# Cross attention, causal attention and a mixture of experts in one kernel: new lists of stages for each engine

## The edit

The list of every engine is in another order. Weight splits stand singly between the stages of the first rounds; the loads are issued in another order, the first eight weights early and the other eight in the loop's round 1. There are six stage buffers for weights where there were five, two for `u` where there were three, and seven for `x1` where there were eight. The banks of some stages change with the order. Waits that another wait in the new order already covers are left out, and some are added (`mask`, `c_cols`, `c_pick`). The work on the tiles is the same.

```diff
-W_STAGES = 5
+W_STAGES = 6
-U_SLOTS = 3
-X1_SLOTS = 8
+U_SLOTS = 2
+X1_SLOTS = 7
+WEIGHTS_FIRST = 8
-LATER = (("Av", "Ak", "Aq", "Ao", "Bk", "Bq"), ("Bv", "Bo", "E0", "E1", "E2"), ("E3", "E4", "E5", "E6", "E7"))
...
 # SyncE: the loads
+            load_tile(0)
+            load_tile(1)
+            load_weight(SPLITS[0])
+            load_weight(SPLITS[1])
+            load_x(2)
+            load_weight(SPLITS[2])
...
-            load_x(0)
-            for m in SPLITS[:3]:
-                load_weight(m)
...
+                if r == 1:
+                    for m in SPLITS[WEIGHTS_FIRST:]:
+                        load_weight(m)
...
 # TensorE
             for r in rounds:
-                subtract_max("B", 2 * r - 4)
+                gate(2 * r - 6)
                 project_v_b(2 * r - 4)
-                gate(2 * r - 6)
...
-                u_transposed(2 * r - 5)
                 o_transposed("B", 2 * r - 4)
                 attend("A", 2 * r - 1)
+                u_transposed(2 * r - 5)
...
+                project_q_a(r)
                 project_v_b(2 * r - 3)
+                expert_pair(0, 2 * r - 5)
                 transpose_gates(2 * r - 5)
-                project_q_a(r)
-                expert_pair(0, 2 * r - 5)
                 scores("A", 2 * r)
+                attend("B", 2 * r - 3)
                 expert_bias_sum(2 * r - 5)
-                attend("B", 2 * r - 3)
...
                 expert_pair(2, 2 * r - 5)
+                project_k_b(r - 1)
                 expert_pair(3, 2 * r - 5)
-                project_k_b(r - 1)
                 project_q_b(r - 1)
...
+                subtract_max("B", 2 * r - 2)
...
 # ScalarE
             for r in rounds:
+                if r == 4:
+                    split_high("E6")
+                    split_high("E7")
+                seed_scores_t(2 * r - 6)
                 raw_values("B", 2 * r - 9)
+                if r == 3:
+                    split_high("Ao")
+                    split_high("Bk")
...
-                later(r)
+                if r == 2:
+                    split_high("Ak")
+                    split_high("Av")
                 high_part_of_pair("x_t", xn_t, "xn", ("A_q_mm",), 2 * r - 4)
...
-                seed_scores_t(2 * r - 4)
...
 # VectorE: a round of the list now begins about half a round later, so the tile numbers move too
-                later(r)
-                low_part_of_pair("x_t", xn_t, "xn", 2 * r - 2)
...
+                if r == 0:
+                    split_low("Ak")
+                    split_low("Av")
+                low_part_of_pair("x_t", xn_t, "xn", 2 * r)
...
+                if r == 1:
+                    split_low("Ao")
+                    split_low("Bk")
+                    split_low("Bq")
+                    split_low("Bv")
...
+                if r == 2:
+                    split_low("E0")
+                    split_low("E1")
+                    split_low("E2")
...
 # GpSimd
-                context_parts(2 * r)
                 finish(2 * r - 9)
-                if r == 0:
+                if r == 1:
                     key_bias("A")
                     key_bias("B")
                     make_picks()
```

More of the change, by code:

```diff
@@ L32 @@
 PAIR_SLOTS = 2
-W_STAGES = 5
+W_STAGES = 6
 Y_SLOTS = 4
-U_SLOTS = 3
-X1_SLOTS = 8
-SPLITS = ("Av", "Ak", "Aq", "Ao", "Bk", "Bq", "Bv", "Bo",
+U_SLOTS = 2
+X1_SLOTS = 7
+WEIGHTS_FIRST = 8
+SPLITS = ("Ak", "Av", "Aq", "Ao", "Bk", "Bq", "Bv", "Bo",
           "E0", "E1", "E2", "E3", "E4", "E5", "E6", "E7")
 SPLIT_AT = {name: n for n, name in enumerate(SPLITS)}
-LATER = (("Av", "Ak", "Aq", "Ao", "Bk", "Bq"), ("Bv", "Bo", "E0", "E1", "E2"), ("E3", "E4", "E5", "E6", "E7"))
 WORK_USES = (
+    ("gate", 0, 3, 3, (("logits", 1, 1),)),
     ("B_v", 0, 1, 2, (("B_v", 1, 1),)),
-    ("gate", 0, 3, 3, (("logits", 1, 1),)),
     ("A_out", 0, 0, 1, (("A_res", 1, 1),)),
-    ("x_t", 0, 1, 0, (("xn_b", 1, 1),)),
-    ("B_out", 1, 3, 3, (("B_res", 1, 1),)),
+    ("x_t", 0, 3, 0, (("xn_b", 1, 1),)),
+    ("B_out", 1, 1, 3, (("B_res", 1, 1),)),
     ("B_values", 0, 2, 2, (("B_or", 1, 1),)),
@@ L63 @@
     ("pair3", 0, 3, 3, (("moe", 9, 9),)),
-    ("u_t", 1, 1, 3, (("u_t_b", 1, 1),)),
     ("B_o_t", 0, 2, 2, (("B_ot_b", 1, 1),)),
     ("A_values", 1, 0, 1, (("A_or", 1, 1),)),
+    ("u_t", 1, 1, 3, (("u_t_b", 1, 1),)),
     ("y_t", 1, 3, 2, (("y_t_b", 1, 1),)),
@@ L71 @@
     ("A_v", 0, 1, 0, (("A_v", 1, 1),)),
-    ("B_max_t", 1, 1, 2, (("B_mt", 1, 1),)),
+    ("B_max_t", 1, 3, 2, (("B_mt", 1, 1),)),
     ("A_o_t", 1, 0, 1, (("A_ot_b", 1, 1),)),
[L74 to L78, removed]
+    ("x_t", 1, 1, 0, (("xn_b", 1, 1),)),
+    ("B_out", 0, 2, 2, (("B_res", 1, 1),)),
+    ("A_out", 1, 0, 1, (("A_res", 1, 1),)),
     ("A_q", None, 1, 0, (("A_qh", 2, 2),)),
+    ("B_v", 1, 3, 2, (("B_v", 1, 1),)),
     ("pair0", 1, 2, 3, (("moe", 9, 3),)),
+    ("gates_t", 1, 0, 3, (("gates_t_b", 1, 1),)),
+    ("B_values", 1, 3, 2, (("B_or", 1, 1),)),
     ("bias", 1, 0, 3, (("moe", 9, 1),)),
-    ("B_values", 1, 3, 2, (("B_or", 1, 1),)),
     ("pair1", 1, 1, 3, (("moe", 9, 5),)),
     ("A_max_t", 0, 0, 0, (("A_mt", 1, 1),)),
-    ("rope_t", 1, 2, 1, (("rope_t_b", 1, 1),)),
-    ("pair2", 1, 3, 3, (("moe", 9, 7),)),
-    ("pair3", 1, 0, 3, (("moe", 9, 9),)),
+    ("rope_t", 1, 3, 1, (("rope_t_b", 1, 1),)),
+    ("pair2", 1, 0, 3, (("moe", 9, 7),)),
     ("B_k", None, 1, 1, (("B_kh", 4, 4),)),
+    ("pair3", 1, 2, 3, (("moe", 9, 9),)),
     ("B_q", None, 0, 1, (("B_qh", 2, 2),)),
@@ L92 @@
     ("y_t", 0, 1, 1, (("y_t_b", 1, 1),)),
[L93 to L98, removed]
+    ("A_values", 0, 2, 0, (("A_or", 1, 1),)),
+    ("B_o_t", 1, 0, 2, (("B_ot_b", 1, 1),)),
+    ("A_v", 1, 1, 0, (("A_v", 1, 1),)),
+    ("A_normalise", 0, 2, 0, (("A_on", 1, 1),)),
+    ("B_max_t", 0, 1, 1, (("B_mt", 1, 1),)),
+    ("A_o_t", 0, 2, 0, (("A_ot_b", 1, 1),)),
 )
@@ L110 @@
     "ld_x0", "ld_x1", "ld_x2", "ld_x3", "ld_x4", "ld_x5", "ld_c0", "ld_c1", "ld_c2", "ld_c3", "ld_c4",
-    "ld_c5", "ld_w0", "ld_w1", "ld_w2", "ld_w3", "ld_w4", "ld_rows_A", "ld_cols", "ld_head",
+    "ld_c5", "ld_w0", "ld_w1", "ld_w2", "ld_w3", "ld_w4", "ld_w5", "ld_rows_A", "ld_cols",
     "ld_bo_A", "ld_rows_B", "ld_rows", "ld_gains", "store",
     "c_zero", "c_zero_bias", "c_ident", "c_dve", "c_ident_bf", "c_pick_zero", "c_pick",
-    "c_fold_A", "w_a", "w_b", "w_gate_a", "w_gate_b", "w_bias_a", "w_bias_b",
+    "c_fold_A", "w_a", "w_b", "w_gate_b", "w_bias_b",
     "st_A", "st_B", "st_1", "st_2", "mv_A", "mv_B", "mv_1", "mv_2", "ve_A", "ve_B", "ve_1", "ve_2", "rstd_A", "rstd_B",
@@ L121 @@
     "B_ot_a", "xn_b", "rope_t_b", "y_t_b", "u_t_b", "A_ot_b", "B_ot_b", "ctx_a", "ctx_b",
-    "A_k_mm", "A_v_mm", "A_q_mm", "B_q_mm", "B_k_mm", "B_v_mm", "A_o_mm", "B_o_mm",
+    "A_k_mm", "A_v_mm", "A_q_mm", "B_q_mm", "B_k_mm", "B_v_mm", "A_o_mm", "B_o_mm", "c_cols",
     "A_qh", "B_qh", "A_kh", "B_kh",
-    "A_seed", "B_seed", "A_seed_t", "A_s", "B_s", "A_max", "B_max", "A_nmh", "B_nmh", "A_nm", "B_nm", "A_mt_tp", "B_mt_tp",
+    "mask", "A_seed", "B_seed", "A_seed_t", "A_s", "B_s", "A_max", "B_max", "A_nmh", "B_nmh", "A_nm", "B_nm", "A_mt_tp", "B_mt_tp",
     "A_mt", "B_mt", "A_sm", "B_sm", "A_exp", "B_exp", "B_probs", "A_pv", "B_pv", "A_or", "B_or", "A_or_tp", "B_or_tp",
@@ L300, in slot_loads @@
             return 16 * (t // slots + 1)
-        def splits_before(r):
-            return sum(len(ms) for ms in LATER[:r])
         last_lag = 5
@@ L344, in store @@
                 sp.dma_start(out[t], y_out[:]).then_inc(sem["store"], 16)
+            load_tile(0)
[4 more added lines that the diff above has]
+            load_weight(SPLITS[2])
+            sp.dma_start(head_rows[:], dram["head_rows"]).then_inc(sem["ld_cols"], 16)
+            sp.dma_start(bias_cols[:], dram["bias_cols"]).then_inc(sem["ld_cols"], 16)
             for n, g in enumerate(("g_xattn", "g_ffn")):
                 load_row(gains[:, n:n + 1], dram[g], "ld_gains")
-            load_x(0)
-            for m in SPLITS[:3]:
-                load_weight(m)
-            sp.dma_start(bias_cols[:], dram["bias_cols"]).then_inc(sem["ld_cols"], 16)
             load_row(rows["bv_A"][:], row_src["bv_A"], "ld_rows_A")
-            load_mask(0)
-            sp.dma_start(head_rows[:], dram["head_rows"]).then_inc(sem["ld_head"], 16)
-            load_tile(1)
+            load_mask(2)
+            load_tile(3)
+            load_weight(SPLITS[3])
             load_row(rows["bo_A"][:], row_src["bo_A"], "ld_bo_A")
-            for m in SPLITS[3:W_STAGES]:
+            for m in SPLITS[4:W_STAGES]:
                 load_weight(m)
@@ L361, in sync_program @@
             load_row(rows["bv_B"][:], row_src["bv_B"], "ld_rows_B")
-            for t in range(2, 2):
-                load_tile(t)
+            for m in SPLITS[W_STAGES:WEIGHTS_FIRST]:
+                load_weight(m)
             for n in ("bo_B", "ln1_w", "ln1_b", "ln2_w", "ln2_b"):
@@ L371, in sync_program @@
             for r in rounds:
[L372 to L377, removed]
```

(224 more changed lines are left out.)

## The computation

```python
def block(x, ctx, mask, g_xattn, g_ffn, ...):                  # x, ctx: (32, 128, 256)
    x = x + tanh(g_xattn) * attention_A(layernorm(x), ctx, mask)    # 16 heads of 16, key mask
    y = layernorm(x)
    q, k = rope(y) @ Wq.T + bq, rope(y) @ Wk.T + bk                 # attention B, causal
    a = softmax(causal(q @ k.T / 4)) @ (y @ Wv.T + bv)
    u = layernorm(y + a @ Wo.T + bo) * ln1_w + ln1_b
    gates = softmax(u @ gate_w.T + gate_b)                          # the best 2 of 8 experts
    moe = sum(gate_e * (u @ expert_w[e].T + expert_b[e]) for e in top2)
    return x + tanh(g_ffn) * (layernorm(u + moe) * ln2_w + ln2_b)
```

## The kernel as it stood

| what | value |
|---|---|
| median of 3 runs | 881.77 us (881.32 to 884.08) |
| the profiled execution | 881.49 us, span 879.7 us |
| PE busy | 769.9 us (88%) |
| VectorE (DVE) busy | 667.9 us (76%) |
| ScalarE (ACT) busy | 563.0 us (64%) |
| GpSimd (POOL) busy | 474.7 us (54%) |
| DMA | 20.71 MB, mean 24 GB/s |

### Profiler output for the unedited kernel

The page is one execution under the profiler, slowest core; times in us unless marked ns, Lnnn a source line. Parts: engine busy times, 40 slices in busy tenths (PEclk is TensorE's granted clock), DMA queues, the critical chain, the costliest instruction groups (busy, mean ns, idle before and its releaser), DMA issues.

```text
span 879.7 us, 23929 instructions
## 1 busy us (share of the span) xinstructions
PE 769.9 (88%) x9348; PEld 618.6 (70%) x9348; DVE 667.9 (76%) x1908; ACT 563.0 (64%) x1268; POOL 474.7 (54%) x854
## 2 busy tenths in 40 slices
PE   0456777999999999999999999999999999998894
PEld 0335656777877778777777787777877877766673
DVE  3344364978888887979797888888797978788665
ACT  2535676776767677777677686767777767764310
POOL 4423234476656566565657665656656565555344
PEclk9999889999999999999999999999999999999877
DMA  7300000000010100000000001010000000000000
GB/s 210 123 15 15 15 15 15 16 15 28 2 35 8 33 10 15 27 16 28 16 27 15 28 1 35 8 34 8 16 27 8 8 8 8 8 8 7 7 7 18
DMA packets 33568, 20.71 MB, mean 24 GB/s; under 512 B 11672, under 2 KB 33456, under 8 KB 33456
## 3 DMA queue, kind: packets, MB, share of 16 engines
q1 hardware_dynamic: 33456, 19.19, 7.5%
HBM read 14.99 MB, written 4.19 MB: 22 GB/s over the span
## 4 chain that ended last, share of the span: by engine, by line
PE 52%; ACT 28%; DVE 13%; issue 3%; SPq 2%; POOL 1%; DMA 1%; POOLq 0%; DVEq 0%
PE bank L394 25%; PE bank L510 8%; ACT bank L715 7%; PE bank L529 7%; DVE neg_max_A L938 5%; ACT bank L724 5%; ACT probs_A L762 4%; ACT probs_B L762 4%; ACT k_heads_B L745 4%; PE bank L548 3%; PE bank L566 3%; DVE moe L1047 2%; PE bank L578 2%; PE bank L538 1%; ACT q_heads_B L734 1%
## 5 line engine op out<-in xcount | busy, mean ns | idle before, releaser
L1235 POOL TENSOR_SCALAR_AFFINE_SELECT probs_B<-probs_B 128x512 f32<-128x512 f32 x128 | 77.3, 640 | 198.5 <-ACT probs_B L762 198.5
L1047 DVE SCALAR_TENSOR_TENSOR moe<-bank,gates,moe 128x256 f32<-128x256 f32 x256 | 123.1, 481 | 23.6 <-PE bank L394 11.5
L724 ACT ACTIVATE bank<-mask_add 128x512 f32<-128x512 bf16 x128 | 76.6, 602 | 58.2 <-DVE neg_max_A L938 58.2
L394 PE MATMUL bank<-w_expertsa,u_t_a 128*128 128x512 f32 x256 | 108.6, 424 | 0.3 <-ACT o_raw L770 0.3
L394 PE MATMUL bank<-w_expertsb,u_t_a 128*128 128x512 f32 x256 | 102.3, 400 | 0.0
L394 PE MATMUL bank<-w_expertsa,u_t_b 128*128 128x512 f32 x256 | 102.1, 399 | 0.0
L938 DVE TENSOR_REDUCE neg_max_B<-bank 128x4 f32<-128x512 f32 x128 | 79.3, 682 | 12.1 <-PE bank L510 12.0
L938 DVE TENSOR_REDUCE neg_max_A<-bank 128x4 f32<-128x512 f32 x128 | 79.5, 683 | 8.7 <-PE bank L510 7.9
L715 ACT ACTIVATE bank<-mask_add 128x512 f32<-128x512 bf16 x128 | 69.9, 629 | 0.0
L715 ACT ACTIVATE bank<-causal_add 128x512 f32<-128x512 bf16 x128 | 69.7, 623 | 0.0
L762 ACT ACTIVATE probs_A<-bank 128x512 f32<-128x512 f32 x128 | 66.2, 603 | 4.4 <-PE bank L548 2.6
(11 more groups left out here) (222 smaller groups left out, 2423.7 us busy)
## 6 DMA issues: line engine op xcount, KB each, us to landing
x_in<-in_x SPq DMA_DIRECT2D x32, 128.0 KB, 2.1
ctx_t<-in_ctxT SPq DMA_DIRECT2D x32, 128.0 KB, 2.2
out<-y_out SPq DMA_DIRECT2D x32, 128.0 KB, 1.7
w_stage<-in_expertsT SPq DMA_DIRECT2D x8, 256.0 KB, 4.3
mask_u<-in_masks SPq DMA_DIRECT2D x32, 32.0 KB, 2.1
w_stage<-in_in_projT SPq DMA_DIRECT2D x3, 256.0 KB, 4.0
w_stage<-in_WvT SPq DMA_DIRECT2D x1, 256.0 KB, 3.6
w_stage<-in_WkT SPq DMA_DIRECT2D x1, 256.0 KB, 4.1
```

What stands on the lines that cost most here:

```text
L394: done = pe.matmul(out_ap, l, r, start=n == 0, stop=n == len(terms) - 1)
L724: act.activation(score_banks[g][:].rearrange("p (h k) -> p h k", k=P), mask_add[t % MASK_SLOTS][:, 1:2, :].to_broadcast([P, GROUP, P]), AC ...
L1047: dve.scalar_tensor_tensor(out=moe[(e + 1) % 2][:], in0=bank[:, (e % 2) * EMBED:(e % 2 + 1) * EMBED], scalar=gates[:, e:e + 1], in1=moe[e ...
L1235: pool.affine_select(out=part, in_=part, compare_op=ALU.is_ge, fill=0.0, base=0, pattern=[[0, GROUP], [1, P]], channel_multiplier=-1).then ...
```

## On the chip

The edit saved 3.8% of the run time.

The changed kernel takes 849.00 us (median of 4 runs, 846.45 to 851.67) against 881.99 us; the ratio is 0.9622, with a 95% interval of 0.9588 to 0.9657. The profiled execution took 849.53 us, its span is 847.8 us.

A forecast was written before the change was run, and what follows sets the result against it. TensorE was taken to bound the equal rounds, and splits and loads ahead of tile 0 the fill. 881.8 - 14 (fill, 20 - 6) - 2 (equal rounds) = 865.8, about 866 us, range 851 to 880 us.

The forecast's parts named there:

- The reading of the start: Fill: weight splits and loads stand ahead of tile 0; with them moved, first scores come near 21 us instead of 41.66.
- the 20 us: Fill: the estimated lead of the first scores, some 20 us, before the charge for the remaining splits.
- a net charge of 6 us for the splits between the first tiles: First tiles: thirteen remaining splits, about 8 us each on ScalarE and VectorE, partly hidden in idle time, cost 6 us net.
- the fill's miss: Fill: the forecast gain was 20 - 6 = 14 us.
- The equal rounds: Middle rounds, bound by TensorE: about 2 us better, with a band of about 10 us to either side.
- the two stages that were named: Equal rounds: keys of B one expert pair earlier and gate ahead of values of B give evictions time; about 2 us.
- The way to the other side: Equal rounds: a stage too early makes PE wait some 1.5 us longer in each of 16 rounds, 24 us; about 890 us.

## Review

### Why the prediction named the right side and too small a size

**The measured outcome.** The kernel went from 881.99 to 849.00 us, below the range of 851 to 880 us. The main cause is the start: work that tile 0 does not need stood ahead of it in three in-order lists. With only the weight splits moved behind the first tile, the old kernel took 867.72 us (881.23 us beside it without the move); with the loads reordered too 865.98 us; with GpSimd's head picks and key bias moved one round back as well 857.93 us. The changed kernel with all splits ahead of tile 0 again took 873.52 us. The Trainium skill says in "PSUM — Partial Sum Buffer", section "Engine vs sequencer instructions", that the queues of ScalarE, VectorE and GpSimd are strict FIFO. The traces agree: ScalarE made the transposed part of tile 0 behind all sixteen splits at 33.95 us before, and at 13.50 us after.

**The reading of the start was right in direction, and in part lucky in size.** It was forecast that splits and loads held the first scores and that these would come some 20 us earlier, near 21 us. They came 24.4 us earlier, at 17.28 us. But with splits and loads alone they came at 27.8 us, 13.8 us earlier. The other 8.8 us at tile 0 came when GpSimd's set-up moved too (19.0 us), and the last 1.7 us with the remaining moves. So the 20 us were nearly met with the help of a term that the forecast did not have.

**The step that failed: a net charge of 6 us for the splits between the first tiles.** Thirteen splits of 0.6 us were forecast to lengthen the way of the first tiles, so that 6 of the 20 us would be lost again. The lead did not shrink: from 24.4 us at the scores of tile 0 it grew to 27.2 us at those of tile 5, which is 8.8 us more than the forecast of these tiles has. In the three runs that moved the splits in the old lists it grew as well, from 12.4 to 15.4 us (splits alone), from 13.8 to 14.8 us (and loads) and from 22.6 to 24.0 us (and GpSimd's set-up). Against the changed kernel with all splits ahead of tile 0, the changed one leads by 24.9 us at tile 0 and by 23.5 us at tile 5: a cost of 1.4 us. The chain of the kernel after has ten of their instructions, 6.4 us between 31.12 and 60.05 us. With all splits ahead of tile 0 these tiles have none of them on their way and gained only 1.4 us by it, so most of the 6.4 us is not lost; what else would have held the chain was not followed up. The kernel before had 2.98 us of splits there itself, five on VectorE, where only eleven of the sixteen stood ahead of tile 0. VectorE had room: it was busy for 25.45 us of the first 50. The other part of the fill's miss (27.2 us in place of 14) are the 4.4 us by which tile 0 came earlier than forecast.

**A cause that was not named.** The gain of the start was put down to splits and loads. GpSimd's set-up stood in the diff, one `r == 0` turned into `r == 1`, and was not priced. It was hidden in the old trace, where VectorE reached the first tile's statistics later still: its inverse root ended near 24.5 us. With the splits gone, three instructions of 1.74, 2.02 and 2.01 us on GpSimd were the next gate, and taking them out gave 8.05 us. The order of loads gave 1.7 us while that gate stood, within the spread of the runs.

**The equal rounds: right side, three times the size.** Some 2 us were forecast from stages moved so that evictions have more time. It was 6.4 us over 13 rounds, with 0.47 us a round from tile 9 to tile 29. One of the two stages that were named, the keys of B one expert pair earlier, is most of it. Put back, a round took 47.56 us in place of 47.14, with 11 waits of up to 0.3 us for the queries of B. The same move alone in the old lists and the old bank table made a round 48.64 us in place of 47.61, as the queries of B then waited 1.17 us a round for the bank of the last expert pair. The other named stage, the gate ahead of the values of B, was not run alone.

**The way to the other side** was a stage too early in a list, 1.5 us a round. The changed kernel's trace shows none, but the keys of B moved alone in the old lists are such a case, at 1.03 us a round: 873.39 us against 857.93.

**What stays open.** From the run with splits, loads and GpSimd's set-up moved (857.93 us) to the changed kernel it is 8.9 us. In the traces 6.5 us of it lie in the equal rounds and 3.3 us in the fill, and the drain gives 0.8 us back. The 3.3 us are no larger than what two traces differed by in a fill of the same order (4.9 us), and were not taken apart; the sixth stage buffer for weights and the other moves of the lists are in them. The order of the loads was priced only with GpSimd's gate in place. GpSimd began the context of tile 0, behind the landing of its mask, at 9.27 us in the kernel before and at 3.81 us after, so part of the 8.05 us may need the new order of the loads; no run has GpSimd's set-up moved with the old one. Nor was the key projection run in the old lists with the last pair's bank changed.

### What to carry to other kernels

In a pipeline of fixed in-order lists, read the first tile's path on its own: everything on any engine that this tile does not need, weights of later stages and constant tables alike, belongs behind it. Here it cost little there: 1.4 us, with a few us of doubt, for 13 splits of 0.6 us on each of two engines. Gates on different engines hide one another; after taking one away, look for the next in the new chain before pricing the gain. When a matmul stage moves, the stages around it become neighbours in their banks: check who reads the bank that the stage behind it will now want.

### What was not expected of the hardware

The granted clock that the profile gives for the start of the kernel before does not fit PE's speed. It is 1.00 for the first 50 us, yet the first 16 score matmuls, at 41.66 us, took 2.13 us. The same 16 took 2.13 us in the kernel after too, at 17.28 us, where the granted clock is 0.50. Later, the same 16 took 1.18 us in the kernel before (start us, us, what):

```profile
83.36 1.18 PE bank L510 x16
```

There the granted clock is 1.00. So both kernels ran these first scores at the lower level, 1.2 GHz. The Trainium skill warns in "TensorE: Matmul & The Clock Gate", section "Seeing it yourself", that clock events in traces of trn2 have been seen to be unreliable. This case agrees, by 2.13 against 1.18 us under the same granted clock of 1.00.

The fill of one order of instructions is not fixed to the microsecond. With only the key projection of B put back, which acts from round 3 on, the first query projection's group of 12 matmuls took 2.92 us where the changed kernel's took 1.87, tile 0 was 1.3 us late and tile 5 was 4.9 us late. In the changed kernel this group ran at a granted clock of 0.84, so at the higher level for a part. In the other run its matmuls lasted 0.41 us and more each, where those of the changed kernel at the higher level lasted 0.28, so it was at the lower level throughout. What made the rest of the 4.9 us was not traced. The runs of that kernel spread over 7.4 us (852.12 to 859.47), those of the changed kernel over 5.2 us, those of the kernel before over 2.8 us. Differences below 5 us in the fill should not be read from a single trace, and the 1.4 us above is one of them: it says that the splits cost little, not how little.
